# A two-stage graph network on one core: an earlier drain of the first pass, x1 split between two batch norms, turns that accumulate, outputs scaled in pieces

## Chip, core, metric

One NeuronCore of a Trainium2 chip runs the whole kernel in one launch. The metric is the device time of the launch in microseconds, the median of several runs. Four things work side by side: TensorE (matrix products; its weight loads are listed apart as PEld), VectorE (DVE), ScalarE (ACT) and GpSimd (POOL); DMA queues are fed from SyncE (SP), ScalarE and GpSimd.

## The reference

Input is x, 64 batches of 128 nodes by 128 features, and a 128 by 128 matrix adj. In short:

```python
h = relu(einsum('ts,bsh->bth', adj, x @ Wg0 + bg0))
h = relu(einsum('ts,bsh->bth', adj, h @ Wg1 + bg1))
for p in 1..4:        # last LSTM state of each window of p nodes goes back into h
    h[:, last of each window] = lstm_last(windows of p nodes of h)
x = layernorm(x + h)                       # called x1 below
agg = einsum('nm,bmd->bnd', A_hat, x)      # A_hat: normalised adj
hid = relu(batchnorm(agg @ W1.T + b1))     # 256 wide, norm over all 8192 rows
o = batchnorm(hid @ W2.T + b2)             # 128 wide
out = layernorm(x + o)
```

The batch norms need the statistics of all rows before any row can be scaled. So the second network falls into passes with a wait between them.

## The kernel before

The batches are cut into 16 chunks of four (512 columns, the size of one PSUM bank; there are eight banks). Each engine has a program of its own, written out by hand, and engines meet only by semaphores; within an engine, order is the order of the code. Nothing plans or reorders it.

**Start and first network.** SyncE and ScalarE queue the loads of adj transposed, of the first weights, of chunk 0 (four loads of one batch each) and of later chunks. TensorE runs warm-up products on a tile of ones (`pe_busy_small`, line 321), then a product that gives the row sums of adj (line 323), then the chunk pipeline of the two graph layers and of the LSTM of window 1 (lines 336 to 364). Chunk 0's aggregation (line 364) waits for each of its four loads; its weight product (line 355) comes after a wait for the second weight matrix. LSTMs of windows 2 to 4 follow until about 312 us.

**First pass** (about 312 to 364 us), software-pipelined by stage over the chunks: h is turned (line 937), added to x, normalised over rows (VectorE: statistics, line 740; aggregation, 746; reciprocal, 756. ScalarE: root, 752; three of four batches, 782. GpSimd: shift, 773; the fourth batch), aggregated with A_hat (948), copied by ScalarE (1022), multiplied by the two halves of W1 (930), evacuated to `hid` by ScalarE (1030), counted by VectorE (1125, 1147). A pair (c, h) below is chunk c and half h of the 256 hidden columns. For the last four chunks (`LATE` = 12) the second half's products are put off (line 955), so that batch norm 1 of half 0 can be closed first; the second half's norm follows behind the first pieces of the second pass.

**Between the passes** GpSimd splits x1 into a high and a low part (`split_kept`, lines 881 and 883): chunks 0 and 1 right after the first pass, the others once both halves of batch norm 1 are done.

**Second pass** (about 364 to 393 us): ScalarE scales each hidden piece with a relu (1066), TensorE multiplies by W2 (962), VectorE evacuates the output to `o_all`, which shares its memory with `hid[0]` (the profile calls it hid), and counts it.

**Third pass** (from 396 us): o is scaled and shifted in place by batch norm 2 (line 777: chunks 0 and 1 by VectorE, `SCALED_BY_DVE` = 2, the rest by GpSimd); TensorE first puts x1's two parts into a bank (967, "kept rows", four chunks ahead, `AHEAD`), then adds the transposed o to it (986, an ordinary fp32 product with an identity, two passes for each batch); then statistics, root, reciprocal, shift, and the scaled rows: the first 3 or 4 of four batches on ScalarE (782), the rest on VectorE (1208), as `end_by_act` says. Where it says 3, ScalarE waits until VectorE has written its row. SyncE stores chunk after chunk.

## Time and profile before

| | us |
|---|---|
| median of 3 runs | 426.54 (426.28 to 427.4) |
| the profiled execution | 426.99 |
| its span in the trace | 424.8 |
| TensorE busy | 407.1 (96%) |
| VectorE busy | 347.9 (82%) |
| ScalarE busy | 299.6 (71%) |
| GpSimd busy | 118.9 (28%) |

The span is the stretch that the trace records; the profiled execution's own time has 2.2 us more around it. Busy shares are means over stages with different limits: TensorE is busy throughout the first 310 us, while in the last 30 us all four engines are close to full. A line of the timeline reads: start in us, duration in us, engine, line of the kernel, operation, output<-input, count, and in brackets how long the engine was idle before and who released it. "x4" merges four operations in a row. A duration contains the latency of an operation, so that operations that follow each other closely start before the one ahead has ended.

### The profile page before, as it was taken

Reading aid. Unit: us, or ns where it says so; the run is one execution under the profiler, and the core shown is the slowest. Engines: PE = TensorE matmul, PEld = TensorE weight load, DVE = VectorE, ACT = ScalarE, POOL = GpSimd, SP = SyncE. Lnnn points to the kernel's source line nnn. Section 1 sums busy time; section 2 is a strip of 40 time slices with the busy share of each in tenths; the row PEclk is TensorE's granted clock in tenths of the full one; section 3 lists DMA queues with packets and bytes.
Section 4 is the critical chain, followed back from the end, with each engine's and each line's share of the span. In section 5 each row is a group of like instructions: output and inputs, shape, how many; then the busy total and the mean of one; then the engine's idle time right before and its main releaser. Section 6 shows DMA issues by size and latency. Waiting matters only on the chain.

```text
span 424.8 us, 6046 instructions
## 1 busy us (share of the span) xinstructions
PE 407.1 (96%) x1997; PEld 320.1 (75%) x1997; DVE 347.9 (82%) x789; ACT 299.6 (71%) x559; POOL 118.9 (28%) x203
## 2 busy tenths in 40 slices
PE   8999999998999999999999999999988999999992
PEld 7788888876778889999998788877865665344792
DVE  2559998899878779788786666899996998898996
ACT  3467776667759567585766555863788999895397
POOL 1635400000000000000000000033684876399682
PEclk9999999999999999999999999999999999999998
DMA  6322210000100000000000000001101230000045
GB/s 186 127 92 101 75 51 0 2 0 2 49 2 1 0 2 0 0 2 1 2 0 0 2 0 2 1 0 49 52 25 52 76 97 2 0 1 2 23 177 198
DMA packets 9038, 15.41 MB, mean 36 GB/s; under 512 B 1200, under 2 KB 2608, under 8 KB 9008
## 3 DMA queue, kind: packets, MB, share of 16 engines
q1 hardware_dynamic: 7488, 12.48, 9.2%
q0 software_dynamic: 656, 2.10, 1.4%
q10 hardware_dynamic: 864, 0.46, 0.4%
q8 instruction: 16, 0.26, 0.3%
q14 instruction: 14, 0.11, 0.1%
HBM read 10.83 MB, written 4.19 MB: 35 GB/s over the span
## 4 chain that ended last, share of the span: by engine, by line
PE 66%; DVE 20%; ACT 9%; issue 4%; POOL 1%; DVEq 0%; POOLq 0%
PE bank L554 8%; PE bank L556 8%; PE bank L555 8%; PE bank L962 6%; PE bank L566 5%; PE bank L568 5%; PE bank L567 5%; ACT normed L782 3%; PE bank L355 3%; PE bank L364 3%; PE bank L350 3%; DVE st L740 3%; PE bank L344 3%; ACT gate L610 2%; DVE bst L1125 2%
## 5 line engine op out<-in xcount | busy, mean ns | idle before, releaser
L610 ACT ACTIVATE gate<-bank,gate_bias 128x512 f32<-128x512 f32 (+1 forms) x182 | 114.6, 668 | 49.9 <-PE bank L568 49.9
L865 POOL TENSOR_TENSOR h_sum<-H_hi,H_lo 128x512 f32<-128x512 f32 x16 | 21.6, 1355 | 234.2 <-DVE H_lo L672 226.9
L554 PE MATMUL bank<-H_hi,w_hi 128*128 128x512 f32 (+1 forms) x182 | 71.1, 390 | 3.1 <-ACT p_gate L383 1.4
L556 PE MATMUL bank<-H_hi,w_lo 128*128 128x512 f32 (+1 forms) x182 | 70.5, 387 | 0.0
L555 PE MATMUL bank<-H_lo,w_hi 128*128 128x512 f32 (+1 forms) x182 | 70.5, 387 | 0.0
L640 DVE TENSOR_TENSOR cell_in<-gate,gate 128x512 f32<-128x512 f32 (+1 forms) x32 | 21.5, 671 | 34.9 <-ACT gate L610 34.9
L566 PE MATMUL bank<-state_hi,w_hi 128*128 128x512 f32 (+1 forms) x128 | 49.1, 384 | 0.2
L568 PE MATMUL bank<-state_hi,w_lo 128*128 128x512 f32 (+1 forms) x128 | 48.8, 381 | 0.0
L567 PE MATMUL bank<-state_lo,w_hi 128*128 128x512 f32 (+1 forms) x128 | 48.7, 380 | 0.0
L616 ACT ACTIVATE cell_tanh<-cell 128x512 f32<-128x512 f32 (+1 forms) x50 | 30.5, 610 | 20.5 <-DVE cell L650 17.7
L554 PEld LDWEIGHTS bank<-H_hi,w_hi 128*128 128x128 f32 x182 | 34.2, 188 | 10.8 <-ACT p_gate L383 1.9
L556 PEld LDWEIGHTS bank<-H_hi,w_lo 128*128 128x128 f32 x182 | 34.2, 188 | 6.8
L555 PEld LDWEIGHTS bank<-H_lo,w_hi 128*128 128x128 f32 x182 | 34.2, 188 | 6.3
L657 DVE TENSOR_TENSOR state<-gate,cell_tanh 128x512 f32<-128x512 f32 (+1 forms) x50 | 34.3, 685 | 1.1 <-ACT cell_tanh L616 0.7
L392 ACT ACTIVATE h<-pre 128x512 f32<-128x512 f32 x16 | 10.1, 632 | 28.4 <-DVE pre L453 28.4
L383 ACT ACTIVATE p_gate<-bank,gate_bias 128x512 f32<-128x512 f32 x48 | 29.6, 687 | 0.0
L566 PEld LDWEIGHTS bank<-state_hi,w_hi 128*128 128x128 f32 x128 | 24.0, 188 | 4.9 <-DVE state_lo L672 1.0
L930 PE MATMUL bank<-hh,w1T 128*128 128x512 f32 x56 | 26.7, 596 | 0.5 <-ACT hh L1022 0.5
L568 PEld LDWEIGHTS bank<-state_hi,w_lo 128*128 128x128 f32 x128 | 24.0, 188 | 4.0
L567 PEld LDWEIGHTS bank<-state_lo,w_hi 128*128 128x128 f32 x128 | 24.0, 188 | 3.9
L650 DVE TENSOR_TENSOR cell<-cell,cell_in 128x512 f32<-128x512 f32 (+1 forms) x32 | 23.0, 719 | 1.1
L672 DVE TENSOR_TENSOR state_lo<-state,state_hi 128x512 fp32r<-128x512 f32 (+1 forms) x32 | 22.3, 697 | 1.1
(131 smaller groups left out, 889.1 us busy)
## 6 DMA issues: line engine op xcount, KB each, us to landing
xr<-in_x_dram SPq DMA_DIRECT2D x16, 256.0 KB, 2.7
xs<-in_x_dram SPq DMA_DIRECT2D x15, 256.0 KB, 2.7
out_dram<-normed SPq DMA_DIRECT2D x15, 256.0 KB, 2.0
w_nat<-in_Wih_dram POOLq DMA_DIRECT2D x4, 256.0 KB, 3.1
w_nat<-in_Whh_dram POOLq DMA_DIRECT2D x3, 256.0 KB, 3.1
xs<-in_x_dram ACTq DMA_DIRECT2D x4, 64.0 KB, 2.8
w1T<-in_W_dram POOLq DMA_DIRECT2D x1, 128.0 KB, 2.9
w2T<-in_W_dram POOLq DMA_DIRECT2D x1, 128.0 KB, 3.2
```

Of the source, the lines that this page charges most:

```text
L383: nc.scalar.activation(p1_gate[lstm % SLOTS][g][:, :], gate_bank[g][:, :], FUNCS[g], bias=gate_bias[:, g:g + 1]).then_inc(p1_gates_out, 1)
L554: nc.tensor.matmul(ps, w_hi[p - 1][0][:, g, :], in_hi, start=True, stop=False)
L555: nc.tensor.matmul(ps, w_hi[p - 1][0][:, g, :], in_lo, start=False, stop=False)
L556: last = nc.tensor.matmul(ps, w_lo[p - 1][0][:, g, :], in_hi, start=False, stop=step == 0)
L566: nc.tensor.matmul(ps, w_hi[p - 1][1][:, g, :], state_hi[x][:, 0:n], start=False, stop=False)
L567: nc.tensor.matmul(ps, w_hi[p - 1][1][:, g, :], state_lo[x][:, 0:n], start=False, stop=False)
L568: nc.tensor.matmul(ps, w_lo[p - 1][1][:, g, :], state_hi[x][:, 0:n], start=False, stop=True).then_inc(gates_made[x], 1)
L610: nc.scalar.activation(gate[x][g][:, 0:n], gate_bank_of(x, g)[:, 0:n], FUNCS[g], bias=gate_bias[:, j:j + 1]).then_inc(gates_out[x], 1)
L616: nc.scalar.activation(cell_tanh[x][:, 0:n], cell[x][:, 0:n], ACT.Tanh).then_inc(tanh_out[x], 1)
L657: nc.vector.tensor_tensor(state[x][:, 0:n], gate[x][O][:, 0:n], cell_tanh[x][:, 0:n], ALU.mult).then_inc(state_made[x], 1)
L930: nc.tensor.matmul(hid_bank[k][h][:, :], w1T[:, h, :], agg2[c], start=True, stop=True).then_inc(hid_made, 1)
L962: nc.tensor.matmul(o_bank[c % len(o_bank)][:, :], w2T[:, h, :], hh_piece[n % len(hh_piece)], start=h == 0, stop=h == HALVES - 1).then_inc( ...
```

## The change

1. Start: five warm-up products instead of eight.
2. The end of the first pass. ScalarE's loop stops after chunk 15's turn is through its first stage, and what is left is written out in a new order: (11,0), the layer norm of chunk 14, chunk 13's copy, root of chunk 15, (12,0), the layer norm of chunk 15, chunk 14's copy, (13,0), chunk 15's copy, and only then (11,1), (14,0), (15,0), then as before. VectorE aggregates chunk 15's statistics ahead of counting (9,1), then takes its reciprocal ahead of counting (10,0) to (11,0), and counts (11,1) between (13,0) and (14,0). TensorE's and VectorE's waits follow a new table, `evacuated_count`.
3. GpSimd splits chunk 2 of x1 between the norms of the two halves instead of after both.
4. In the third pass the product with the identity gets `is_transpose=True`, still added to what the bank holds.
5. VectorE scales only chunk 0, in two pieces of 256 columns, and TensorE begins chunk 0 after the first piece; ScalarE scales chunk 1; GpSimd the rest, as before.
6. `end_by_act` gives ScalarE three rows of chunk 13 instead of four; VectorE gets the fourth.

```diff
-            pe_busy_small(8)
+            pe_busy_small(5)
...
-            return 2 if c >= CHUNKS - 2 else 3 + c % 2
+            return 2 if c >= CHUNKS - 2 else 3 if c == CHUNKS - 3 else 3 + c % 2
...
-        def scale_outputs(engine, c, counter):
-            here = o_all[:, columns(c)]
+        def scale_outputs(engine, c, counter, lo=0, hi=COLS):
+            here = o_all[:, c * COLS + lo:c * COLS + hi]
...
+        EVACUATED_LATE = [(LATE - 1, 0), (LATE, 0), (LATE + 1, 0), (LATE - 1, 1), (LATE + 2, 0), (LATE + 3, 0), (LATE, 1), (LATE + 1, 1)]
+
+        def evacuated_count(c, h):
+
+            if c < LATE - 1:
+                return HALVES * c + h + 1
+            return HALVES * (LATE - 1) + EVACUATED_LATE.index((c, h)) + 1
...
+            pool.wait_ge(bn1_done, 1)
+            split_kept(SPLIT_FIRST)
             pool.wait_ge(bn1_done, HALVES)
-            for c in range(SPLIT_FIRST, CHUNKS):
+            for c in range(SPLIT_FIRST + 1, CHUNKS):
                 split_kept(c)
...
                     if c >= SLOTS:
-                        pe.wait_ge(hid_out, hidden_count(c - SLOTS, HALVES - 1 if c - SLOTS < LATE else 0))
+                        pe.wait_ge(hid_out, evacuated_count(c - SLOTS, HALVES - 1 if c < LATE else 0))
...
                 for c in range(LATE, CHUNKS):
-                    if c >= LATE + SLOTS:
-                        pe.wait_ge(hid_out, hidden_count(c - SLOTS, 1))
+                    pe.wait_ge(hid_out, evacuated_count(c - SLOTS, 1))
...
-                if c < SCALED_BY_DVE:
-                    pe.wait_ge(scaled_by_dve, c + 1)
-                else:
-                    pe.wait_ge(scaled_by_pool, c + 1 - SCALED_BY_DVE)
+                if c == 1:
+                    pe.wait_ge(scaled_by_act, 1)
+                elif c > 1:
+                    pe.wait_ge(scaled_by_pool, c - 1)
                 for b in range(NB):
+                    if c == 0 and b % (NB // 2) == 0:
+                        pe.wait_ge(scaled_by_dve, b // (NB // 2) + 1)
                     last = nc.tensor.matmul(mix_rows(c)(b), o_all[:, c * COLS + b * T:c * COLS + (b + 1) * T], ident[:, :],
+                                            is_transpose=True,
                                             start=False, stop=b == NB - 1 or (c >= TAIL and b == MAIN - 1))
...
-            for j in range(EARLY, CHUNKS + HIDDEN):
+            for j in range(EARLY, CHUNKS):
                 first_pass(j)
+            evacuate_hidden(LATE - 1, 0)
+            act_ln_end(act, CHUNKS - 2)
+            act.wait_ge(hid_made, hidden_count(LATE - 1, 1))
+            act_aggregated(act, LATE + 1)
+            ln_root(act, CHUNKS - 1, (CHUNKS - 1) % RING)
+            evacuate_hidden(LATE, 0)
+            act_ln_end(act, CHUNKS - 1)
+            act_aggregated(act, LATE + 2)
+            evacuate_hidden(LATE + 1, 0)
+            act_aggregated(act, LATE + 3)
+            evacuate_hidden(LATE - 1, 1)
+            evacuate_hidden(LATE + 2, 0)
+            evacuate_hidden(LATE + 3, 0)
             evacuate_hidden(LATE, 1)
...
+            act.wait_ge(bn2_done, 1)
+            nc.scalar.activation(o_all[:, columns(1)], o_all[:, columns(1)],
+                                 ACT.Identity, bias=shift[:, 2, :], scale=scale[:, 2, :]).then_inc(scaled_by_act, 1)
...
-            hidden_stats(1)
+            if start != CHUNKS - 1:
+                hidden_stats(1)
             if start is not None:
                 ln_aggr(dve, start, start % RING)
+            if start == CHUNKS - 1:
+                hidden_stats(1)
...
             def late_hidden():
-                dve.wait_ge(bst_out, hidden_count(LATE - 1, 1))
+                ln_rstd(dve, CHUNKS - 1, (CHUNKS - 1) % RING)
+                for h in range(HALVES):
+                    hidden_stats(LATE - 2, h)
+                hidden_stats(LATE - 1, 0)
+                dve.wait_ge(bst_out, HALVES * (LATE - 1) + 1)
                 dve.wait_ge(counts_made, 3)
                 join_first_chunks(0)
                 hidden_stats(LATE, 0)
                 first_sums(dve, 0, 1)
-                for c in range(LATE + 1, CHUNKS):
-                    hidden_stats(c, 0)
+                hidden_stats(LATE + 1, 0)
+                hidden_stats(LATE - 1, 1)
+                hidden_stats(LATE + 2, 0)
+                hidden_stats(LATE + 3, 0)
...
-            for j in range(begun, LATE + STATS):
+            for j in range(begun, CHUNKS + LN):
                 dve_first_pass(dve, j)
...
-            for c in range(SCALED_BY_DVE):
-                scale_outputs(nc.vector, c, scaled_by_dve)
+            for half in (0, COLS // 2):
+                scale_outputs(nc.vector, 0, scaled_by_dve, half, half + COLS // 2)
```

## Rows read from the trace of the kernel before

**Rows 1.** The page, part 4: the chain of work by engine.

```profile
PE 66%; DVE 20%; ACT 9%; issue 4%; POOL 1%; DVEq 0%; POOLq 0%
```

**Rows 2.** Timeline of the start, TensorE's weight loads.

```profile
0.98 3.48 PEld L300 LDWEIGHTS bank<-ones 128*128 128x128 f32 x16 [0.98 <-POOL ones L273]
...
4.34 0.55 PEld L323 LDWEIGHTS bank<-adjT,ones 128*128 128x128 f32 x2
...
4.77 2.35 PEld L364 LDWEIGHTS bank<-adjT,xs 128*128 128x128 f32 x16
...
7.16 0.30 PEld L355 LDWEIGHTS bank<-agg,wg 128*128 128x128 f32 x2
```

**Rows 3.** DMA issues around 2.5 to 2.7 us; last number: us from issue to landing.

```profile
xs<-in_x_dram ACTq DMA_DIRECT2D x1, 64.0 KB, 3.2
wg<-in_Wg_dram ACTq DMA_DIRECT2D x1, 64.0 KB, 4.1
```

**Rows 4.** Timeline of the drain, ScalarE.

```profile
352.80 1.25 ACT L1030 ACTIVATE hid<-bank,cols 128x512 f32<-128x512 f32 x2
353.94 1.25 ACT L782 ACTIVATE x<-res,shift_row,rstd 128x128 f32<-128x128 f32 x3
...
355.61 0.30 ACT L752 ACTIVATE root<-mean_var,eps 128x4 f32<-128x4 f32 x1
...
356.61 1.26 ACT L782 ACTIVATE x<-res,shift_row,rstd 128x128 f32<-128x128 f32 x3
```

**Rows 5.** Timeline of the drain, GpSimd and VectorE.

```profile
353.36 0.20 POOL L773 TENSOR_TENSOR shift_row<-neg_mean,rstd 128x4 f32<-128x4 f32 x1 [0.49 <-DVE rstd L756]
...
354.62 0.68 DVE L1125 BATCH_NORM_STATS2 bst<-hid 128x6 f32<-128x512 f32 x1
...
355.21 0.36 DVE L746 BATCH_NORM_AGGREGATE mean_var<-st 128x2 f32<-128x6 f32 x4
...
356.07 0.16 DVE L756 RECIPROCAL rstd<-root 128x4 f32<-128x4 f32 x1
```

**Rows 6.** The chain in order of time: start, length, what.

```profile
368.66 24.32 PE bank L962 x56
...
397.82 0.47 PE bank L967 x2
...
400.51 0.30 DVE normed L1208
```

**Rows 7.** Instructions of line 777 (scaling o), ns min/median/max, first and last start.

```profile
L777 POOL TENSOR_SCALAR hid<-hid,scale,shift x14: 770/772/1034, 396.1 to 414.2; 128x512 f32<-128x512 f32 x14
L777 DVE TENSOR_SCALAR hid<-hid,scale,shift x2: 547/736/926, 396.1 to 396.5; 128x512 f32<-128x512 f32 x2
```

**Rows 8.** Timeline of the third pass's opening.

```profile
396.13 2.71 POOL L777 TENSOR_SCALAR hid<-hid,scale,shift 128x512 f32<-128x512 f32 x3 [1.52 <-DVE shift L837]
...
396.66 1.16 PE L986 MATMUL bank<-ident,hid 128*128 128x128 f32 x8
...
397.85 0.89 DVE L740 BATCH_NORM_STATS2 st<-bank 128x6 f32<-128x128 f32 x4 [0.41 <-PE bank L986]
...
399.21 0.89 DVE L740 BATCH_NORM_STATS2 st<-bank 128x6 f32<-128x128 f32 x4
```

**Rows 9.** Timeline of the first pass: four turns of one chunk.

```profile
331.58 0.66 PE L937 MATMUL bank<-ident,h_sum 128*128 128x128 f32 x4
```

**Rows 10.** Timeline: root of chunk 2; aggregation and root of chunk 15.

```profile
402.06 0.30 ACT L752 ACTIVATE root<-mean_var,eps 128x4 f32<-128x4 f32 x1
...
419.38 0.35 DVE L746 BATCH_NORM_AGGREGATE mean_var<-st 128x2 f32<-128x6 f32 x4
...
420.29 0.55 ACT L752 ACTIVATE root<-mean_var,eps 128x4 f32<-128x4 f32 x1
```

**Rows 11.** Busy us of PE, PEld, DVE, ACT, POOL, then granted clock, DMA.

```profile
340.00:350.00 10.00, 10.00 (x52) 6.45 (x51) 9.90 (x42) 10.00 (x25) 8.01 (x17) 1.00 0.34 99
...
400.00:402.00 2.00, 2.00 (x17) 1.88 (x16) 2.00 (x17) 1.45 (x4) 1.30 (x4) 1.00 0.00 0
```

More of the change, by code:

```diff
@@ L242, in build @@
         hh_out, o_begun, o_made, o_out, ost_out = (sem(n) for n in ("hh_out", "o_begun", "o_made", "o_out", "ost_out"))
-        scaled_by_dve, scaled_by_pool, mix_made = sem("scaled_by_dve"), sem("scaled_by_pool"), sem("mix_made")
+        scaled_by_dve, scaled_by_act, scaled_by_pool, mix_made = (
+            sem(n) for n in ("scaled_by_dve", "scaled_by_act", "scaled_by_pool", "mix_made"))
         AGG1, H1, Z2, H2, CELL = 0, 2, 3, 4, 6
@@ L705, in build @@
         BY_ACT = range(0, 3)
-        SCALED_BY_DVE = 2
+        SCALED_AHEAD = 2
         hT_bank, agg2_bank, o_bank = bank[4:6], bank[6:8], bank[4:8]
@@ L886, in third_pass @@
             def third_pass(j):
-                if j + SCALED_BY_DVE == CHUNKS - 1:
+                if j + SCALED_AHEAD == CHUNKS - 1:
                     pool.wait_ge(o_out, CHUNKS)
-                if j + SCALED_BY_DVE < CHUNKS:
-                    scale_outputs(nc.gpsimd, j + SCALED_BY_DVE, scaled_by_pool)
+                if j + SCALED_AHEAD < CHUNKS:
+                    scale_outputs(nc.gpsimd, j + SCALED_AHEAD, scaled_by_pool)
                 c = at_chunk(j, END_DVE)
@@ L1042, in first_pass @@
                             act.wait_ge(state_out[y], STEPS_BEFORE[-1])
-                    for h in range(HALVES if c < LATE else 1):
+                    for h in range(HALVES):
                         evacuate_hidden(c, h)
@@ L1123, in hidden_stats @@
                 if stats is not None:
-                    dve.wait_ge(hid_out, HALVES * stats + h + 1)
+                    dve.wait_ge(hid_out, evacuated_count(stats, h))
                     nc.vector.bn_stats(stats_of(h, stats), hid[h][:, columns(stats)]).then_inc(bst_out, 1)
@@ L1145, in hidden_stats @@
             def hidden_stats(c, h):
-                dve.wait_ge(hid_out, hidden_count(c, h))
+                dve.wait_ge(hid_out, evacuated_count(c, h))
                 nc.vector.bn_stats(stats_of(h, c), hid[h][:, columns(c)]).then_inc(bst_out, 1)
@@ L1154, in late_hidden @@
             def late_hidden():
-                dve.wait_ge(bst_out, hidden_count(LATE - 1, 1))
+                ln_rstd(dve, CHUNKS - 1, (CHUNKS - 1) % RING)
+                for h in range(HALVES):
+                    hidden_stats(LATE - 2, h)
+                hidden_stats(LATE - 1, 0)
+                dve.wait_ge(bst_out, HALVES * (LATE - 1) + 1)
                 dve.wait_ge(counts_made, 3)
```

## The prediction

> **What bounds the kernel now.** I read the chain of work that ended last first [rows 1]: two thirds of the span is TensorE, a fifth VectorE, a tenth ScalarE. Whatever the change does, it can only win where the chain leaves a steadily busy TensorE or starts late. In order of time there are three such places. The start: the warm-up products run without a gap from 0.98 us, and the row-sum product and chunk 0's aggregation stand behind them in TensorE's queue [rows 2]; all of the first network then hangs on the chunk pipeline that starts here. The drain of the first pass: about 352 to 364 us, where the last norm (chunk 15) is an alternation of VectorE, ScalarE, GpSimd and TensorE [rows 4, 5]. It ends in the second pass, 24.3 us of back-to-back TensorE [rows 6]. Last, the third pass from 396 us on: TensorE opens it by waiting for scaled outputs [rows 8], then VectorE is busy 2.00 of 2.00 us [rows 11], and in the end ScalarE is the late one: chunk 15's root starts 0.56 us after its statistics are there (419.38 + 0.35 to 420.29) [rows 10].
>
> **Start: 8 to 5 warm-up products.** Each is two passes at a pitch of (3.48 - 0.33)/15 = 0.21 us, so six passes fewer are 1.3 us, and the row sums could start at 4.34 - 1.26 = 3.08 [rows 2]. But the inputs are the next limit. The fourth block of chunk 0 is issued at about 2.13 (the last of four issues that fill 0.73 to 2.59) and takes 3.2: it lands at 5.3 [rows 3]. Before, its two passes began near 5.85 (the seventh load of the sixteen that start at 4.77). Now they can begin at 5.38: 0.5 us. Next comes the second weight matrix, issued at 2.61 and landing 4.1 later, at 6.7 [rows 3]; TensorE waits for it ahead of chunk 0's weight product, which began at 7.16. So 7.16 - 6.75 = **0.41 us**, and it goes through to the end, as chunk loads after that are triggered by TensorE itself. Bounds: 0.5 above; below, -0.3, if the clock rises later because TensorE now has a hole while it waits for blocks 3 and 4 (passes of rows 2 shrink to half their pitch at about 5.5 us; chunk 1's eight passes at the slow pitch would be 1.7 instead of 0.9).
>
> **Drain, ScalarE.** Before, it evacuates (11,0) and (11,1) together at 352.80 and starts chunk 14's norm at 353.94. Now only (11,0) stands ahead (0.58); the norm then waits for its shift at 353.36 + 0.20 [rows 4, 5], so it starts at 353.59 and ends with its 1.15 at 354.74. Chunk 13's copy (0.52) follows, and root 15 could start at 355.26, before 355.61. **VectorE**: (9,1)'s statistics (354.62 to 355.21, 0.59) move behind the aggregation of chunk 15, which ends at about 355.09 instead of 355.57. So root 15 is at 355.26; the reciprocal, which had stood behind a count until 356.07 [rows 5], follows the root's 0.30 and the usual 0.06, at 355.62: **0.45 us** earlier. The shift, the norm of chunk 15 (356.61 to 356.16), its aggregation on TensorE, its copy and (15,0) follow each other with no other queue late: (11,1), moved behind chunk 15's copy, takes 0.58 in the gap that ScalarE had before (14,0), and (10,0), (10,1), (11,0) are counted by VectorE before it needs (13,0). TensorE's second halves now wait for (11,1) only with chunk 13, which comes 2 us after it. The table of batch norm 1 and the 24.3 us behind it move as a whole. I take 0.45, bounds 0.3 and 0.5.
>
> **x1's split** for chunk 2 (1.9 us of GpSimd) moves in front of the second half's norm. GpSimd had sat idle for 1.52 us before the outputs' scaling [rows 8], so nothing waits for it; it now runs beside VectorE's short steps. Nought, up to 0.1 us of loss.
>
> **Third pass, opening.** Now: VectorE scales chunk 0 and chunk 1, 547 and 926 ns, GpSimd's first scaling takes 1034 against 770 for the others [rows 7]. VectorE's second ends about 0.3 us after GpSimd's first (396.13 + 1.03 = 397.16; 396.5 + 0.93 = 397.4). I read this as the two shutting each other out: GpSimd waited 0.26 for the first, which is the time that VectorE's 512 columns hold it off (half of them: 0.13), and the second waited for GpSimd. The Trainium skill (SBUF — State Buffer, Who interferes with whom) says so too, that such a pair of operations blocks one another wholly; by that rule the second piece of the new kernel is held up. The new kernel cuts chunk 0 in two. The first piece costs 0.547 - 0.13 = 0.41, to 396.47. The second is asked for while GpSimd, waiting since 396.13, takes its turn, 0.13 earlier than before, to 397.03; the piece then ends 0.16 behind it, at 397.19. Two turns remain. TensorE's period of 1.36 (from 397.85 to 399.21, where the statistics wait for it) less 0.47 for the two kept products [rows 6] is eight passes, 0.11 each. Four turns took 0.66 [rows 9], so two take 0.44, with 0.05 to start: 397.68. Statistics of chunk 0 start at 397.71 against 397.85, **0.14** earlier. If the piece instead slips in ahead of GpSimd, it ends at 396.78 and the statistics start at 397.30, 0.55 earlier. I take the lower, since in [rows 7] GpSimd got in between two operations queued behind each other.
>
> **Adding turns.** Four blocks cost 8 passes, 1.16 us with the last one's end [rows 8]; as turns 0.66 [rows 9], some 0.5 us less on TensorE for each chunk. Its period of 1.36 is about VectorE's: from chunk 1's statistics at 399.21 [rows 8] to chunk 15's, some 0.92 ahead of its aggregation at 419.38 [rows 10], (418.46 - 399.21)/14 = 1.375. So TensorE no longer sets any date but the first two: chunk 1's statistics had waited for it until 399.21; now they follow chunk 0's statistics and aggregation, 0.89 + 0.38 with their latencies, of which I take 1.23 start to start, instead of 1.36: at 398.94, 0.27 earlier in all. From there VectorE is full, and the other fourteen chunks gain nothing by the turns. Chunk 1's scaling by ScalarE is one operation of 512 columns, as its evacuations are (0.6 to 0.7), and ScalarE has nothing else until chunk 0's root: it ends at about 396.8, long before TensorE's turn 1.
>
> **Tail.** ScalarE needs (420.29 - 402.06)/13 = 1.40 a chunk [rows 10], more than VectorE, and was 0.56 us behind it at chunk 15. The change gives one row of chunk 13 to VectorE. On ScalarE it is (2 x 1.40 - 2 x 0.2)/7 = 0.34 (seven rows and two roots for two chunks, a root's start to start taken as 0.2), on VectorE 0.30 [rows 6]. ScalarE's bound for root 15: 420.29 - 0.27 - 0.34 = 419.68. VectorE's: 419.38 - 0.27 + 0.30 = 419.41, plus 0.35, plus 0.03 = 419.79. The later one counts, so **0.50 us**. ScalarE's three rows of chunk 13 now also wait for VectorE's row, which is done at about 418.5, while ScalarE gets there at 418.65: covered by 0.1 us. If that cover goes, the root moves with it by as much. With the piece ahead of GpSimd this term would be 0.9.
>
> **Sum.** 0.41 + 0.45 + 0.50 = 1.36 us. The profiled execution was 426.99 (span 424.8 and 2.2 around it); it becomes 425.6. The median of the runs is 0.45 below it, 426.54, so **425.2**. Bounds of the terms together: -0.3 + 0.3 + 0.3 and 0.5 + 0.5 + 0.9, that is 426.2 to 424.6. A difference under 0.3%, 1.28 us, cannot be told from none, and my sum is just past that line.
>
> **Rivals.** (a) The forecast, terms near the sums above: chance 0.5, 425.2. (b) One of the two openings gives nothing: the inputs at the start land later than in this trace (the old kernel had 0.5 us of slack against that, the new one has none), or VectorE's balance eats the tail. For it: both ends are within 0.1 us of another queue. Then 0.5 us is missing: 425.7, within 0.3%; chance 0.25. (c) The second piece goes ahead of GpSimd: 424.7; chance 0.15. (d) Slower: TensorE's clock falls to its lower level in the third pass. For it: 128 passes become 64 turns, and TensorE, now full, will idle about a third of each 1.36 us. Against it: the clock is at 1.00 through the first pass, which has turns among its products [rows 11], and each chunk keeps two 512-column products. The skill (TensorE: Matmul & The Clock Gate, Part 4: PE-mode transpose) says that the full clock doesn't come on for turns; that rule speaks against this edit, the trace has no stretch of turns alone. Price from rows: at the lower level a pass of 128 has a pitch of 0.21 [rows 2], four turns 0.84, and the two kept products at double their 0.47 are 0.94: 1.8 us a chunk against VectorE's 1.37. It decides as soon as TensorE needs more than that. Over twelve chunks it costs 5.2 us: 430.4; if the clock falls only halfway, about 428. Chance 0.05. (e) The shorter warm-up leaves the clock low for the first chunks: two chunks' passes at the slow pitch and the two 512-column passes cost up to 1.5 us against nothing won there: 426.8, with the other two terms only level. Chance 0.05. That the turn in accumulation doesn't save its pass would cost 0.2 to 0.3 us of the opening only; it is inside (b).
>
> **How the numbers follow.** The range takes (a), (c) and (b) with the bounds of the terms and leaves (d) and most of (e) out: 424.3 to 426.3. Faster by over 0.3% needs under 425.26: half of (a)'s spread and (c), 0.48. Within 0.3%: the rest of (a), (b), part of (e): 0.45. Slower: (d) and the worst of (e), 0.07.
>
> **What would show it.** In the profile after: chunk 0's weight product at 6.75 instead of 7.16; from chunk 15's reciprocal to the second pass all of it 0.45 earlier relative to the first pass; the first statistics 1.65 us after VectorE's first scaling begins (1.79 before), with the second piece ending just behind GpSimd's first scaling; 64 turns with idle time behind them, at a clock of 1.00; VectorE without a gap until chunk 15; root 15 waiting for VectorE and not for ScalarE's rows. The prediction is wrong if the clock drops, if the start doesn't move, or if VectorE has gaps in the third pass.

## The result, and the profile after

| | before | after |
|---|---|---|
| median of 5 runs (lowest to highest) | 427.03 us (426.28 to 427.4) | 424.9 us (424.72 to 426.37) |
| ratio of the medians, 95% interval | | 0.9962 [0.9951, 0.9974] |
| profiled execution | 426.99 us | 425.02 us |
| its span | 424.8 us | 422.7 us |

The changed kernel is 0.38% faster, 1.6 us by the ratio and 2.1 us by these medians and by the two spans (424.8 - 422.7). The forecast was 425.2. Its sum was 1.36 us, so some of the gain comes from where the prediction expected none. The page of the changed kernel, part 1 (busy time of each engine) and part 4 (the chain by engine; before it stood in [rows 1]):

```profile
PE 401.0 (95%) x1927; PEld 311.5 (74%) x1927; DVE 347.2 (82%) x790; ACT 300.1 (71%) x559; POOL 118.4 (28%) x203
...
PE 63%; DVE 21%; ACT 9%; issue 4%; DMA 1%; POOL 1%; ACTq 0%; DVEq 0%; POOLq 0%
```

TensorE lost 6 us of work (407.1 to 401.0) and the kernel 2: most of that work had cover. A DMA is new in the chain; that is the start. The timeline of the start, TensorE's loads, answers to [rows 2]:

```profile
0.98 2.21 PEld L301 LDWEIGHTS bank<-ones 128*128 128x128 f32 x10 [0.98 <-POOL ones L274]
3.07 0.55 PEld L324 LDWEIGHTS bank<-adjT,ones 128*128 128x128 f32 x2
3.49 0.97 PEld L365 LDWEIGHTS bank<-adjT,xs 128*128 128x128 f32 x4
5.29 1.68 PEld L365 LDWEIGHTS bank<-adjT,xs 128*128 128x128 f32 x12 [0.82 <-DMA xs<-in_x_dram]
7.00 0.30 PEld L356 LDWEIGHTS bank<-agg,wg 128*128 128x128 f32 x2
```

The row sums start at 3.07 instead of 4.34, and TensorE then waits 0.82 us for the third block of chunk 0. Chunk 0's weight product starts at 7.00 instead of 7.16. The drain of the first pass, ScalarE, VectorE and GpSimd, answers to [rows 4, 5]:

```profile
353.06 0.20 POOL L774 TENSOR_TENSOR shift_row<-neg_mean,rstd 128x4 f32<-128x4 f32 x1 [0.49 <-DVE rstd L757]
...
353.29 1.26 ACT L783 ACTIVATE x<-res,shift_row,rstd 128x128 f32<-128x128 f32 x3
...
354.43 0.38 DVE L747 BATCH_NORM_AGGREGATE mean_var<-st 128x2 f32<-128x6 f32 x4
...
354.73 0.66 DVE L1154 BATCH_NORM_STATS2 bst<-hid 128x6 f32<-128x512 f32 x1
354.90 0.22 POOL L768 TENSOR_SCALAR neg_mean<-mean_var 128x4 f32<-128x4 f32 x1 [0.81 <-DVE mean_var L747]
354.93 0.29 ACT L753 ACTIVATE root<-mean_var,eps 128x4 f32<-128x4 f32 x1
...
355.30 0.16 DVE L757 RECIPROCAL rstd<-root 128x4 f32<-128x4 f32 x1
```

The aggregation now stands ahead of the count, and the reciprocal at 355.30 follows its root at once. The same stretch of line 778 (scaling o), which answers to [rows 7], and of the turns, line 998 (ns min/median/max, first and last start):

```profile
L778 POOL TENSOR_SCALAR hid<-hid,scale,shift x14: 762/768/897, 394.7 to 412.4; 128x512 f32<-128x512 f32 x14
L778 DVE TENSOR_SCALAR hid<-hid,scale,shift x2: 412/601/790, 394.6 to 394.9; 128x256 f32<-128x256 f32 x2
...
L998 PE MATMUL bank<-ident,hid x64: 270/272/305, 395.6 to 414.4; 128*128 128x128 f32 x64
```

The timeline from the last output statistics to the third pass, which answers to [rows 8]; its second row, the add to two means, is the one that the prediction never looked at:

```profile
392.24 0.70 DVE L1223 BATCH_NORM_STATS2 bst<-bank 128x6 f32<-128x512 f32 x1 [0.23 <-PE bank L972]
...
392.97 0.23 DVE L834 TENSOR_SCALAR bst<-bst,cols 128x2 f32<-128x2 f32 x1
...
393.88 1.88 PE L306 MATMUL bank<-x,ident 128*128 128x512 f32 x4
...
394.36 0.22 DVE L846 SCALAR_TENSOR_TENSOR shift<-neg_bmean,scale,cols 128x1 f32<-128x1 f32 x1
...
394.69 2.42 POOL L778 TENSOR_SCALAR hid<-hid,scale,shift 128x512 f32<-128x512 f32 x3 [2.78 <-DVE shift L846]
...
396.26 0.89 DVE L741 BATCH_NORM_STATS2 st<-bank 128x6 f32<-128x128 f32 x4 [0.53 <-PE bank L998]
...
397.49 0.86 DVE L741 BATCH_NORM_STATS2 st<-bank 128x6 f32<-128x128 f32 x4
```

And chunk 15's end, which answers to [rows 10]:

```profile
417.87 0.38 DVE L747 BATCH_NORM_AGGREGATE mean_var<-st 128x2 f32<-128x6 f32 x4
...
418.29 0.45 ACT L753 ACTIVATE root<-mean_var,eps 128x4 f32<-128x4 f32 x1
```

**Where the 2.1 us went.** Distances between the starts of the same instructions in both traces:

| stretch | before | after | gain | forecast |
|---|---|---|---|---|
| to chunk 0's weight product | 7.16 | 7.00 | 0.16 | 0.41 |
| to chunk 15's residual in the first pass | 345.97 | 345.82 | 0.15 | 0 |
| to batch norm 1's shift, half 0 (the drain) | 10.34 | 9.89 | 0.45 | 0.45 |
| that shift to the last output statistics (the second pass) | 29.53 | 29.53 | 0 | 0 |
| last output statistics to batch norm 2's shift | 2.80 | 2.12 | 0.68 | 0 |
| batch norm 2's shift to chunk 0's row statistics (the opening) | 2.05 | 1.90 | 0.15 | 0.14 |
| from there to chunk 15's root | 22.44 | 22.03 | 0.41 | 0.36 |
| to the end | 4.51 | 4.41 | 0.10 | 0 |

The gains add up to 2.10. Below, "the way from norm 2" is the distance from the last output statistics to chunk 0's row statistics: 4.85 before, 4.02 after.

### The profile page after: what moved, and what is told of

Read it like the earlier page. It is cut to its first block, busy times and chain, and to the rows that moved or that the text cites. A ratio compares the mean times of both kernels' runs of the same rounds, so it can differ in the third digit from the quotient of the medians.

```text
span 422.7 us, 5910 instructions
## 1 busy us (share of the span) xinstructions
PE 401.0 (95%) x1927; PEld 311.5 (74%) x1927; DVE 347.2 (82%) x790; ACT 300.1 (71%) x559; POOL 118.4 (28%) x203
## 4 chain that ended last, share of the span: by engine, by line
PE 63%; DVE 21%; ACT 9%; issue 4%; DMA 1%; POOL 1%; ACTq 0%; DVEq 0%; POOLq 0%
PE bank L555 7%; PE bank L557 7%; PE bank L556 7%; PE bank L972 6%; PE bank L567 5%; PE bank L569 5%; PE bank L568 5%; ACT normed L783 3%; PE bank L356 3%; PE bank L351 3%; DVE st L741 3%; PE bank L365 3%; PE bank L345 3%; ACT gate L611 3%; DVE bst L1154 2%
```

## The experiments

In the trace of before, the step that shrank by 0.68 us holds one instruction that is longer than its like. Timeline of before, VectorE adding the output bias to chunk 15's two means, and GpSimd:

```profile
393.33 1.28 POOL L883 TENSOR_TENSOR x_lo<-x,x_hi 128x512 fp32r<-128x512 f32 x1
...
393.73 0.91 DVE L825 TENSOR_SCALAR bst<-bst,cols 128x2 f32<-128x2 f32 x1
```

It takes 0.91 us and ends at 394.64, 0.03 after GpSimd's last subtraction for x1's split (393.33 + 1.28 = 394.61). In the changed kernel the same instruction takes 0.23, since GpSimd, one chunk ahead, has finished. **Theory:** VectorE was held off until GpSimd's operation was over, and splitting chunk 2 early took the hold away. **Rival:** the 0.68 comes with the rest of the third pass, and the split is worth nothing, as predicted.

**after_split_late**: the change without its part 3.

```diff
-            pool.wait_ge(bn1_done, 1)
-            split_kept(SPLIT_FIRST)
             pool.wait_ge(bn1_done, HALVES)
-            for c in range(SPLIT_FIRST + 1, CHUNKS):
+            for c in range(SPLIT_FIRST, CHUNKS):
```

> The changed kernel, but GpSimd splits chunk 2 of x1 after both norms again. In the trace after, the addition of the bias to chunk 15's two means (VectorE, 128x2) takes 0.23 us, before it took 0.91, while GpSimd's last subtraction for the split ran. Theory A: that VectorE operation was shut out until GpSimd's subtraction had ended, and the earlier split moved GpSimd's end out of its way. It expects here 0.9 us for that operation again, an end equal to the end of GpSimd's last subtraction, and a kernel 0.6 to 0.7 us slower than the changed one. Theory B (my prediction): the place of the split costs nothing, the 0.91 was a chance of that one execution; it expects 0.2 us and a difference under 0.1 us.

Timeline of this kernel:

```profile
392.75 1.29 POOL L892 TENSOR_TENSOR x_lo<-x,x_hi 128x512 fp32r<-128x512 f32 x1
...
393.14 0.93 DVE L834 TENSOR_SCALAR bst<-bst,cols 128x2 f32<-128x2 f32 x1
```

The long instruction is back and again ends (394.07) with GpSimd's (394.04). Statistics to shift: 2.82 us. Ratio 0.9981 [0.9967, 0.9995] against 0.9962 of the whole change, profiled execution 425.76 against 425.02, way from norm 2 4.73 us against 4.02: the part predicted at nothing carries about 0.7 us in the traces (the two ratios' intervals just overlap). This shows that the split sets it, but not yet what holds VectorE.

**before_two_adds**: the kernel before, in which only that one instruction is cut in two of one column each. GpSimd's work stays where it is.

```diff
-                add_to_means(2, c, ROW_B2).then_inc(ost_out, 1)
+                at = 6 * c + 3
+                for n in (at + 1, at + 4):
+                    mean_n = bst[2][:, n:n + 1]
+                    last = nc.vector.tensor_scalar(mean_n, mean_n, cols[:, ROW_B2:ROW_B2 + 1], None, ALU.add)
+                last.then_inc(ost_out, 1)
```

> The kernel before, with only one thing changed: the bias is added to chunk 15's two means by two VectorE operations of one column each instead of one of two columns. GpSimd's split stays where it was. Theory A, in the form that the lock needs an operation that spreads over both ports: one column can't, as the one-column scaling of the variance took 0.13 us beside a running subtraction; the two operations take about 0.2 us together and the kernel is 0.6 to 0.7 us faster than before. If any VectorE operation waits for GpSimd there, or if the 0.91 was chance, nothing changes (within 0.1 us).

```profile
393.42 1.29 POOL L883 TENSOR_TENSOR x_lo<-x,x_hi 128x512 fp32r<-128x512 f32 x1
...
393.85 0.34 DVE L1190 TENSOR_SCALAR bst<-bst,cols 128x1 f32<-128x1 f32 x2
```

The timeline shows both operations of one column done in 0.34 us inside GpSimd's 1.29: not held. So the hold came with both at once, a GpSimd operation under way and VectorE's two-column form of the instruction; here, with either one missing, it was gone. The Trainium skill (SBUF — State Buffer, Who interferes with whom) has VectorE's two-port modes and GpSimd exclude one another, and "VectorE: DVE Perf Modes" (Mode 2×_2P) has such a mode give each port one half of the same operand, split along its outermost dimension. The traces agree, down to an operation of two columns (0.91 against 0.23 us). Yet the median says otherwise: 426.67 of 12 runs against 426.7 of 26, ratio 0.9997 [0.9986, 1.0007]. The way from norm 2 shrank from 4.85 to only 4.45, and this trace has a wait that the traces of before and of before_split_early (below) don't have. Its waits of VectorE in the third pass (us in total, times, longest), and the timeline there:

```profile
DVE normed L1212 <- DMA out_dram<-normed: 0.9, 1, 0.9
```

```profile
411.90 0.41 DVE L1212 TENSOR_SCALAR normed<-bank,mean_var,rstd 128x128 f32<-128x128 f32 x1 [0.85 <-DMA out_dram<-normed]
```

The ring of output buffers had one store land late.

**before_split_early**: the kernel before with part 3 of the change alone (the first diff of this section, reversed).

> The kernel before, with only chunk 2's split moved between the two norms. Theory A: the stretch from chunk 15's output statistics to the last shift is 2.80 us with the lock and 2.12 without (both seen twice); here GpSimd's last subtraction ends 1.9 us earlier and it is 2.12. Of these 0.68 the opening gives back up to 0.2, as the two filler products and the products with the identity on TensorE then start late; 0.5 us faster in all. Rival: the third pass gives it all back, as the medians of the run with two one-column additions did (no difference); then nothing, within 0.15 us.

Statistics to shift fell to 2.12, as in the whole change, but the shift to the row statistics rose from 2.05 to 2.34: 4.46 in all, 0.39 less than before and not 0.68. Profiled execution 426.22, median 426.57 of 11 runs against 426.72, ratio 0.9996 [0.9987, 1.0005]. Two kernels with the hold taken out of the kernel before, and in both about 0.3 of the 0.7 us is gone again within two microseconds. TensorE is why: eight kept products and two fillers (`pe_busy`, four passes) stand ahead of the first o in its queue. Timeline of this kernel:

```profile
394.55 1.88 PE L305 MATMUL bank<-x,ident 128*128 128x512 f32 x4
...
396.26 1.05 PE L988 MATMUL bank<-ident,hid 128*128 128x128 f32 x8
```

VectorE had scaled chunk 0 by 395.83 (395.28 + 0.55), and the products with the identity began at 396.26, when the fillers left the array. In the kernel before they had followed the scaling at once.

**after_products**: the change without its part 4.

```diff
                     last = nc.tensor.matmul(mix_rows(c)(b), ...
-                                            is_transpose=True,
                                             start=False, ...
```

> The changed kernel with ordinary products with the identity in place of the turns in the third pass. My prediction: TensorE sets only the first two dates. Chunk 0's last two blocks take 0.2 us longer, chunk 1 0.1 more, so 0.3 to 0.4 us slower, VectorE still full from chunk 1 on. Rival: TensorE would be the bound of the third pass again, at 1.36 us a chunk against VectorE's 1.375, with no slack at all, and jitter adds up: 1 us or more slower.

The way from norm 2 is 4.45 instead of 4.02, ratio 0.9971 [0.9961, 0.998]; its trace also waits 0.3 us for a store. The traces side by side, with after_one_piece from below (chunk 0 scaled in one operation, as in the kernel before, or in two pieces):

| way from norm 2, us | one piece | two pieces |
|---|---|---|
| passes, split late (held) | 4.85 (before) | not run |
| passes, split early | 4.46 (before_split_early) | 4.45 (after_products) |
| turns, split late (held) | not run | 4.73 (after_split_late) |
| turns, split early | 4.00 (after_one_piece) | 4.02 (after) |

With the hold gone, the turns are worth 0.43 to 0.46 and the pieces nothing. The 0.12 between before and after_split_late is not the price of the turns with the hold in place, as these two differ in the pieces too. Timeline of after_split_late:

```profile
395.49 1.12 DVE L778 TENSOR_SCALAR hid<-hid,scale,shift 128x256 f32<-128x256 f32 x2
...
395.96 0.44 PE L996 MATMUL bank<-ident,hid 128*128 128x128 f32 x2
396.67 0.44 PE L996 MATMUL bank<-ident,hid 128*128 128x128 f32 x2 [0.27 <-DVE hid L778]
```

TensorE makes two turns and stands until the second piece is there, 1.12 us after the first began; one piece of 512 columns took 0.55 in before. With one piece the four turns (0.63) could have begun at about 396.09, and the way would be about 4.34: an estimate from these rows, not run. By it the turns are worth about 0.5 with the hold too, and the pieces cost 0.4 there and nothing elsewhere. Split and turns then nearly add up: 0.39 and 0.43 make 0.82 of the 0.83 us.

**after_pool_waits**: GpSimd begins its scaling only when VectorE's two pieces are done.

```diff
             pool.wait_ge(bn2_done, 1)
+            pool.wait_ge(scaled_by_dve, 2)
```

> The changed kernel, but GpSimd begins to scale outputs only once VectorE has scaled both pieces of chunk 0. Theory A (the two shut each other out at the opening): the second piece then ends about 0.45 us earlier (0.6 us after the first begins, against 1.12), chunk 0's statistics start 0.4 us earlier, and as VectorE has no gap behind them, the kernel is about 0.4 us faster, if TensorE's turn of chunk 2 (scaled by GpSimd some 0.3 later) is still in time. Rival: pieces of 256 columns simply cost 0.55 each; then the statistics start where they were and chunk 2 comes later: 0 to 0.3 us slower.

Timeline:

```profile
393.70 1.88 PE L306 MATMUL bank<-x,ident 128*128 128x512 f32 x4
...
394.43 0.73 DVE L778 TENSOR_SCALAR hid<-hid,scale,shift 128x256 f32<-128x256 f32 x2
...
395.42 0.60 PE L999 MATMUL bank<-ident,hid 128*128 128x128 f32 x4
...
396.06 0.89 DVE L741 BATCH_NORM_STATS2 st<-bank 128x6 f32<-128x128 f32 x4 [0.89 <-PE bank L999]
```

The pieces now take 0.73 together instead of 1.12 and are done at 395.16, yet the way is 4.01 against 4.02. The four turns start at 395.42, as soon as the fillers leave the array. In the changed kernel two limits coincided: the second piece behind GpSimd (394.62 + 1.12 = 395.74), and the fillers (393.88 + 1.88 = 395.76). Ratio 0.9952 [0.994, 0.9965]; the 0.3 us that its median lies below the changed kernel's is not in this step.

**after_one_piece**: chunk 0 scaled in one operation of 512 columns.

```diff
-            for half in (0, COLS // 2):
-                scale_outputs(nc.vector, 0, scaled_by_dve, half, half + COLS // 2)
+            scale_outputs(nc.vector, 0, scaled_by_dve)
```

> The changed kernel, but VectorE scales chunk 0 in one piece of 512 columns. Since the second piece of 256 waits for GpSimd's first scaling, which a single piece gets ahead of, one piece should be as good or better: done 0.55 us after it begins, first turn behind the fillers at about 0.9, statistics at 1.6 to 1.7 us (1.64 with two pieces, in all traces with them). My prediction's reading (two pieces better than one by 0.14 with the turns) would put the statistics at 0.6 + 0.66 = 1.3 if the fillers did not matter. Total within 0.1 us of the changed kernel, or slightly faster.

The way is 4.00 us, ratio 0.9949 [0.9937, 0.9962]. Scaling in pieces (part 5's first half) gains nothing here. Its ratio lies 0.0013 below the change's all the same, which tells how little such a difference of the ratios says.

**after_pool_waits_filler1** and **after_pool_waits_filler0**: GpSimd waits as above, and TensorE runs one filler (the edit shown) or none (the line goes).

```diff
             pool.wait_ge(bn2_done, 1)
+            pool.wait_ge(scaled_by_dve, 2)
...
-            pe_busy(o_bank[0], 2)
+            pe_busy(o_bank[0], 1)
```

> GpSimd waits for VectorE's two pieces, as in the run before this one, and TensorE runs one filler product (two passes of 512 columns, about 0.85 us) instead of two ahead of the third pass. In the run with GpSimd waiting, the pieces were done 0.73 us after they began, but the first turn came only 0.99 after, when the last filler had ended, and the statistics gained only 0.02 us. Theory: the fillers are the next limit of the opening. Then the turns start behind the second piece, at 0.78, and the statistics 1.25 to 1.45 us after the scaling begins (1.63 in both kernels with two fillers); 0.2 to 0.4 us faster than with two. Rival: the first turn has a latency of its own; no change. The granted clock stays at 1.00 if one filler is enough to keep it.

> GpSimd waits for VectorE's pieces and TensorE runs no filler product ahead of the third pass. With one filler the stretch from the last output statistics to chunk 0's statistics fell from 4.01 to 3.64 us, and now the second piece should be what it waits for: 3.6 to 3.64 again, so no gain over one filler. What it tells apart: whether the fillers are needed for the clock. If they are, the turns and kept products take twice their pitch for a while and the stretch to root 15 grows past 22.0; if not, the granted clock stays at 1.00 through 1.5 us of idle time.

Both give 3.64 us, 0.38 less than the change, with ratios of 0.9946 [0.9933, 0.996] and 0.9943 [0.9931, 0.9955] (424.46 and 424.52 us). Timeline of the one without fillers, and its windows (busy us of PE, PEld, DVE, ACT, POOL, then granted clock, DMA):

```profile
395.11 0.46 PEld L999 LDWEIGHTS bank<-ident,hid 128*128 128x128 f32 x4 [1.53 <-ACT hid L1125]
...
395.85 0.89 DVE L741 BATCH_NORM_STATS2 st<-bank 128x6 f32<-128x128 f32 x4 [0.53 <-PE bank L999]
```

```profile
393.50:395.10 1.60, 0.51 (x3) 0.08 (x1) 1.29 (x7) 1.39 (x3) 0.00 (x0) 1.00 0.00 0
395.00:397.00 2.00, 1.86 (x12) 1.58 (x13) 1.43 (x8) 0.40 (x1) 1.50 (x2) 1.00 0.04 8
```

The weight loads stood still for 1.53 us and the clock stayed at 1.00, and the four loads that follow take 0.46 together. The fillers bought nothing in this stretch, and beside GpSimd's wait the second one cost 0.37 us of the way (4.01 to 3.64). The whole kernel shows less of it: against after_pool_waits the medians are 0.1 us lower, the ratios 0.0006 and 0.0009, inside the intervals. One filler without GpSimd's wait wasn't tried; there the second piece, done at 395.74 in the changed kernel, would still be the limit.

**after_warm8**: eight warm-up products again.

```diff
-            pe_busy_small(5)
+            pe_busy_small(8)
```

> The changed kernel with eight warm-up products again. My prediction: chunk 0's weight product 0.41 later. After four traces with five products (6.83 to 7.15) and two with eight (7.16 and 7.35) I expect 0.2 to 0.25 later on average, since block 3 of the input lands at 4.9 to 5.7 and varies more than that; the kernel 0.2 us slower than the changed one. Rival: with five, the clock of TensorE rises later, and eight is no slower.

Chunk 0's weight product starts at 7.05. Over the traces, the four kernels with eight products have it at 7.16, 7.35, 7.02 and 7.05, mean 7.15; the nine that have five and the loads in the old order lie between 6.54 and 7.15, mean 6.91. So part 1 is worth about 0.24 us, with a scatter as large as itself. The ratio, 0.9962 [0.9949, 0.9974], is that of the change, so the whole kernel's time doesn't show the 0.24.

**after_count_first**: VectorE counts (9,1) ahead of chunk 15's aggregation, as before; ScalarE keeps its new order, and VectorE still takes its reciprocal ahead of counting (10,0).

```diff
-            if start != CHUNKS - 1:
-                hidden_stats(1)
+            hidden_stats(1)
             if start is not None:
                 ln_aggr(dve, start, start % RING)
-            if start == CHUNKS - 1:
-                hidden_stats(1)
```

> The changed kernel, but VectorE counts (9,1) before it aggregates chunk 15's statistics, as before; ScalarE's new order stays. My prediction: both engines had to change their order. Chunk 15's residual to the shift of norm 1 took 10.34 us in all traces of the old order and 9.88 in all of the new. Here the aggregation ends 0.6 later, ScalarE is free for root 15 about 0.35 earlier than it was but must wait, so the 0.45 goes back to about 0.0 to 0.1: 10.2 to 10.35, and the kernel about 0.4 us slower than the changed one. Rival: ScalarE's order alone wins most of it; 9.9 to 10.0.

```profile
354.45 0.36 DVE L747 BATCH_NORM_AGGREGATE mean_var<-st 128x2 f32<-128x6 f32 x4
...
354.85 0.30 ACT L753 ACTIVATE root<-mean_var,eps 128x4 f32<-128x4 f32 x1 [0.28 <-DVE mean_var L747]
...
355.18 0.18 DVE L757 RECIPROCAL rstd<-root 128x4 f32<-128x4 f32 x1 [0.36 <-ACT root L753]
```

Its timeline shows ScalarE standing idle for 0.28 us ahead of the root. The drain takes 10.23 us, against 10.34 before and 9.89: the early aggregation is worth 0.34. The other 0.11 is not ScalarE's. Chunk 15's root starts 2.48 us after its residual (at 352.37 in this trace), as it did before (355.61 - 353.13), so without the early aggregation ScalarE's order moves the root by nothing. What gains the 0.11 is VectorE's reciprocal, which follows the root by 0.33 instead of 0.46 (356.07 - 355.61), as no count stands ahead of it. VectorE's two moves without ScalarE's weren't run. (Its trace started early, with the weight product at 6.54, so its own time, 424.76, says little on this.)

**after_four_rows**: the change without its part 6.

```diff
-            return 2 if c >= CHUNKS - 2 else 3 if c == CHUNKS - 3 else 3 + c % 2
+            return 2 if c >= CHUNKS - 2 else 3 + c % 2
```

> The changed kernel, but ScalarE writes four rows of chunk 13 again. From chunk 0's statistics to root 15 the traces show 22.03 us (21.97 to 22.03) with three rows and 22.40 to 22.44 before, where chunk 1's statistics came 0.13 later. My prediction: ScalarE's bound takes over, root 15 is 0.23 later (0.34 less the 0.11 by which VectorE was the later one): 22.25, the kernel 0.2 to 0.3 us slower. Rival: VectorE saves its row and ScalarE catches up; 22.0.

```profile
417.57 0.35 DVE L747 BATCH_NORM_AGGREGATE mean_var<-st 128x2 f32<-128x6 f32 x4
...
418.48 0.55 ACT L753 ACTIVATE root<-mean_var,eps 128x4 f32<-128x4 f32 x1
```

VectorE is 0.3 us earlier and ScalarE 0.2 later than in the changed kernel, and the root stands 0.56 behind the statistics, as before. Chunk 0's statistics to chunk 15's root: 22.26 against 22.03, so the row is worth 0.23. The median is 425.02 (ratio 0.9962 [0.9949, 0.9975]), which can't tell 0.2 us.

**after_best_loads**: GpSimd's wait, one filler, chunk 1's load issued behind that of the small vectors, and chunk 2's behind adj.

```diff
-            load_x(sp, 1)
             sp.dma_start(cols[:, :], vectors).then_inc(cols_in, 16)
-            load_x(sp, 2)
+            load_x(sp, 1)
             sp.dma_start(adj_sb[:, :], adj[0]).then_inc(adj_in, 16)
+            load_x(sp, 2)
```

> GpSimd waits for the pieces, one filler, and at the start SyncE issues the 256 KB load of chunk 1 behind the small vectors, and chunk 2's behind adj. In all traces with five warm-up products TensorE waits 0.4 to 0.9 us for block 3 of chunk 0, which lands at 4.9 to 5.4 while chunk 1's load shares the DMA engines. Theory: it then lands 0.2 to 0.4 earlier, chunk 0's weight product at 6.5 to 6.7 (6.71 to 7.15 so far), 0.2 us faster than with one filler alone. Rivals: the second weight matrix (landing 6.3 to 6.8) or a lower clock for longer takes it back; chunk 2's load comes too late (needed at about 7.3) and costs up to 0.3.

The weight product starts at 7.00: the last two blocks of chunk 0 landed at about 5.0 and 5.8, no earlier than elsewhere. Ratio 0.9941 [0.9929, 0.9953], 424.48 us. With the two kernels with fewer fillers it makes three that lie at 424.5 (ratios 0.9941 to 0.9946) against 424.9 (0.9962) of the change.

## Why the prediction was right or wrong

**The time** came out 0.3 us below the forecast, and that closeness is in part luck. The forecast took 1.36 us from a median of 426.54, where the median of five runs is 427.03; the traces differ by 2.10. The start gave less than the sum held, and a step put at nothing gave the most.

**x1's split: "Nought, up to 0.1 us of loss"** is the step that failed. It measured 0.68 us of gain in the trace of after, up to batch norm 2's shift (as far as chunk 0's statistics 0.39 of it arrive where the split comes alone, 0.71 beside the turns and the pieces), and undoing it gave the hold back (after_split_late). The argument was that GpSimd sat idle for 1.52 us ahead of the scaling [rows 8], so that nothing waited for it. True of its results; but VectorE waited for its being busy. The same exclusion had been read out of [rows 7] one paragraph later, for operations of 512 columns, and was not looked for at an operation of two. The row needed was in the trace: 0.91 us for the add to two means, where the same form takes 0.23 without a neighbour.

**Start, 0.41 us**: the mechanism was right, only the size was off. Row sums at 3.07 (forecast 3.08), then the wait for the inputs. But the weight product came at 7.00 instead of 6.75, and 0.24 earlier in the mean. Two terms were mis-sized. The forecast waited only for the fourth block, until 5.38. In the trace of after the third, issued at 1.64, took 3.61 us to land (the 3.2 of [rows 3] had been taken for the fourth), and its passes began at 5.29. From there TensorE's own queue, and not the second weight matrix, sets the weight product: twelve loads in 1.68 us without a gap, some of them at the slow pitch. Timeline of after_split_late, the load that came early:

```profile
3.49 0.97 PEld L365 LDWEIGHTS bank<-adjT,xs 128*128 128x128 f32 x4
4.86 2.32 PEld L365 LDWEIGHTS bank<-adjT,xs 128*128 128x128 f32 x12 [0.40 <-DMA xs<-in_x_dram]
```

Here the block landed 0.43 us earlier than in the changed kernel, and the twelve loads took 2.32 instead of 1.68; they go at the slow pitch (0.97 for four) until later. There the pitch took what the inputs gave, which is rival (e) in small: a part of the gain, not a loss. It isn't always so: in after_count_first the block's passes began at 4.96 and the twelve loads took 1.55. What makes the pitch change when it does is not shown. The granted clock of the rows doesn't tell the two pitches apart: in the trace of before it reads 1.00 from 1 to 7 us, with 5 to 7 passes a microsecond up to 6 us and 11 in the next.

**Drain, 0.45 us**: 0.45 measured. Of VectorE's two moves the early aggregation is worth 0.34 and the early reciprocal 0.11 (after_count_first), both with ScalarE's new order in place. The reciprocal started at 355.30; the forecast had it at 355.62, less the 0.31 that the drain as a whole began earlier.

**Opening, 0.14 us**: 0.15 measured, and the pieces behaved as forecast. The first took 0.41 us (412 ns), the second ended 0.15 behind GpSimd's first scaling (394.69 + 0.90 = 395.59, 395.74), so rival (c) is out. But the agreement is partly luck. The forecast's opening, two turns behind the second piece, is what after_split_late shows: 1.91 us instead of 2.05, 0.14 earlier. In the changed kernel the shift comes 0.7 earlier, the fillers (until 395.76) are a second limit at the same place, which the step had not counted, and all four turns stand behind them. There neither the pieces (after_one_piece) nor a free VectorE (after_pool_waits) moves the date. The turns do.

**Adding turns**: four take 0.60 to 0.63 us in place of 1.05 to 1.16 [rows 8]. The prediction let them count at "the first two" dates only, and at the first for two of the four blocks, the other two being done while the second piece was awaited; the expectation of after_products was 0.3 to 0.4 us in all. Measured are 0.43 at the first date and 0.13 at the second, as behind the fillers all four blocks count. Chunk 1's statistics start 1.23 us after chunk 0's, as forecast (1.36 before). Its scaling on ScalarE took 0.81 us instead of 0.6 to 0.7, and nothing waited for it.

**Tail, 0.23 of the 0.50 us**: 0.23 measured (after_four_rows). The root starts 0.04 us after the aggregation's end (417.87 + 0.38 to 418.29), where it had been 0.56. The chain of the changed kernel runs through ScalarE from 400.3 us on; its pieces around that root:

```profile
416.98 0.53 ACT root L753
417.50 0.81 ACT normed L783 x3
418.31 0.18 issue
418.49 0.86 ACT normed L783 x2
```

So VectorE and ScalarE are level at chunk 15, where the prediction had VectorE the later by 0.11. VectorE waits for no one between chunk 0's statistics and chunk 15's root, as forecast.

**Rival (d), the clock**: not seen. Windows of the changed kernel in the third pass, for [rows 11]:

```profile
400.00:402.00 2.00, 1.16 (x6) 0.79 (x6) 2.00 (x16) 1.95 (x7) 1.83 (x5) 1.00 0.36 129
```

TensorE is idle for two fifths and the clock is 1.00; a turn still takes 272 ns in the median, from the first to the last chunk. The Trainium skill (TensorE: Matmul & The Clock Gate, Part 4: PE-mode transpose) says that the full clock doesn't come on for transposes. This trace, with two products of 512 columns a chunk among the turns, doesn't agree: the clock stays at 1.00. A stretch of turns alone wasn't run.

**Open.** Two kernels with only the hold taken out of the kernel before show 0.4 us in their traces and nothing in their medians (0.0 and 0.15 us, intervals of about 0.4 us either side); one trace holds a late store, which may be why, and a gain of 0.4 us (ratio 0.9991) lies inside both intervals. And 0.15 us of the difference between before and after lies between 7 and 352 us, where nothing was changed; over all the traces that stretch is 345.74 to 346.01 us.

## What to carry to other kernels

An engine that nothing waits for can still stand in the way by being busy: in a chain of short steps look for the one that is several times as long as its like, and ask whose operation ends at the same moment. When two kernels differ in more than one part, their difference is the price of neither: before and after_split_late lay 0.12 apart because turns that gained were set off by pieces that cost, and only the row of the wait (0.27 for the second piece) told so. And after a gain look for what now coincides with the critical step: fillers that had been free became a limit beside the second piece, and removing both took another 0.38 us from the way, where removing the piece's wait alone took nothing (the fillers alone weren't tried).

## What was not expected of the hardware

- VectorE's add on a 128 by 2 tile took 0.91 and 0.93 us beside a 1.28 us operation of GpSimd, and 0.23 without it; two adds on 128 by 1 tiles took 0.34 beside the same operation.
- TensorE's granted clock stayed at 1.00 over an idle stretch of its loads of 1.53 us (four turns then took 0.67 us, against 0.60), and through 64 turns.
- At the start two things varied from trace to trace, when the inputs landed and how long the slow pitch lasted: in the nine kernels with five warm-up products the same weight product started between 6.54 and 7.15 us.
- A store out of a ring of four buffers made VectorE wait in 2 of 14 traces, 0.85 and 0.3 us.
